# Scores of pairs 2 to 20 from zero-padded copies of Q, and V of ten tiles ahead of K

### What does this kernel compute?

```python
q, k, v = ln(x) @ Wq.T, ln(x) @ Wk.T, ln(x) @ Wv.T
scores = jnp.einsum('bsqhd,bthd->bqhst', qh, kh) / 8.0
a_dot = jnp.einsum('bqhst,bthd->bsqhd', softmax(scores), vh)
sigma_q = elu(q)
a_mem = sigma_q @ memory / (sigma_q @ memory_norm)
x = x + a_dot * (1.0 - w) + a_mem * w          # w = sigmoid(memory_weight)
h = ln(x)
x = x + ((silu(h @ w_gate * s_gate) * (h @ w_up * s_up)) @ w_down * s_down)
```

### What does the change do?

It does five things. Pairs 2 to 20 take their scores by matmuls over all 128 rows: for each head of a pair VectorE copies its 64 rows of Q into a tile whose other 64 rows are zero, so that the other head's rows of K count for nothing. Each of these two matmuls waits for the exponential of its own bank. In the first stage K of the first 512 rows comes after V of ten tiles, the next two after two tiles more each; the loads of K's weights follow later tiles, and VectorE takes moments and normalization of one tile after the other. Projections of the second block's Q come in other pairs, and norms stand within the fill rather than ahead of it. Which of the two banks a fill group takes follows from what is open at that point. The steps of the second normalization shift by a few, which is left out here.

```diff
-Q1_AT = {3: (0,), 5: (1,), 8: (2,), 11: (3,), 14: (4, 5), 15: (6,), 16: (7, 8), 17: (9, 10), 18: (11,), 19: (12, 13),
-         20: (14, 15)}
+Q1_AT = {1: (0,), 2: (1,), 3: (2,), 5: (3,), 8: (4,), 11: (5,), 14: (6, 7), 15: (8,), 16: (9, 10), 17: (11, 12),
+         18: (13,), 19: (14,), 20: (15,)}
...
+PAD = range(2, F_FROM)
...
+        groups = md + f[0:1] + mf[0:2] + f[1:3] + mf[2:4] + f[3:4]
+    elif P == 0:
+        return parts_of(norms + [("q", 1, 0), ("q", 2, 0), ("qn", 1, 0)])
+    else:
+        big = [("q", P + 2, 0)] if P < 14 else []
+        big += [("q", j, 1) for j in js]
+        small = [("qn", js[0], 1)] if len(js) == 2 else []
+        groups = md + big[:1] + mf[0:2] + ls + big[1:] + small + mf[2:4]
+    parts = parts_of(groups)
+    n = len(parts)
+    if P in MEM_AT or P in ELU_AT:
+        return parts_of(norms) + parts
+    for at, norm in reversed(list(zip((3, 7), norms))):
+        parts.insert(at * n // 16, (norm, 0))
+    return parts
...
-KN_AT = {i: (i - 6,) for i in range(6, 14)}
-KN_AT.update({14: (8, 9), 15: (10, 11)})
-SQUARE_AT = {i: (i - 6,) for i in range(6, 14)}
-SQUARE_AT.update({14: (8, 9), 15: (10, 11)})
-PRO_KN = [("kn", m) for m in range(12)]
-
-POST = [("k", 3, 0), ("k", 3, 1), ("k", 3, 2), ("q", 0, 0), ("kn", 12), ("kn", 13), ("k", 3, 3), ("kn", 14), ("qn", 0, 0)]
-Q_FIRST = POST[3:4]
-PAIRS = [pair_groups(P) for P in range(32)]
+KN_AT = {11: (0, 1), 12: (2, 3), 13: (4, 5), 14: (6, 7), 15: (8, 9)}
+SQUARE_AT = KN_AT
+
+MAX_AT = {13: (0, 1), 14: (2, 3), 15: (4, 5)}
+PRO_KN = [("kn", m) for m in range(10)]
+
+POST = [("kn", 10), ("kn", 11), ("k", 3, 0), ("k", 3, 1), ("k", 3, 2), ("q", 0, 0), ("kn", 12), ("kn", 13),
+        ("k", 3, 3), ("kn", 14), ("qn", 0, 0)]
+Q_FIRST = [("q", 0, 0)]
+PARTS = [pair_parts(P) for P in range(32)]
...
+BANK = {}
+BEHIND = {}
+_last = [None, None]
+for _g, _c in (parts_of(PRO_KN + [g for g in POST if g[0] in ("kn", "qn")]) + [x for p in PARTS for x in p]
+               + parts_of(FFN_ORDER)):
+    if _c == 0:
+
+        _open = [b for b in range(2) if _last[b] and _last[b][1] < group_size(_last[b][0]) - 1]
+        _b = 1 - _open[0] if _open else min(range(2), key=lambda b: -1 if _last[b] is None else GI[_last[b][0]])
+        BANK[_g] = _b
+        BEHIND[_g] = _last[_b][0] if _last[_b] else None
+        _last[_b] = [_g, 0]
+    else:
+        _last[BANK[_g]][1] = _c
...
+K_AFTER = {9: 0, 11: 1, 13: 2}
 KV = []
 for _i in range(16):
     KV.append(("v", _i))
-    if _i % 4 == 0 and _i > 0:
-        KV += [("k", _i // 4 - 1, kc) for kc in range(4)]
+    if _i in K_AFTER:
+        KV += [("k", K_AFTER[_i], kc) for kc in range(4)]
...
+        qpad = [[fused[:, 4 + 2 * p + h, :] for h in range(2)] for p in range(2)]
...
-                if c == 0 and gi >= 2:
-                    t.wait_ge(S["ffree"], gi - 1)
+                if c == 0 and BEHIND[key]:
+                    t.wait_ge(S["ffree"], GI[BEHIND[key]] + 1)
...
-                if k == 0 and P >= 1:
+                if k == 0 and P in PAD:
+                    t.wait_ge(S["qpad"], 2 * PAD.index(P) + 2)
+                elif k == 0 and P >= 1:
                     t.wait_ge(S["ffree"], GI["q", P % 16, P // 16] + 1)
+                if P in PAD:
+                    for h in range(2):
+                        t.wait_ge(S["ex"], 2 * n - 3 + h)
+                        ins = t.matmul(sbank[2 * (n % 2) + h][:], k_fm[:, kc, k * 128:(k + 1) * 128],
+                                       qpad[P % 2][h], start=True, stop=True)
+                    ins.then_inc(S["sc"], 1)
+                    return
...
-                if i % 4 == 0:
+                if i in K_AFTER:
                     for kc in range(4):
-                        project_k(i // 4 - 1, kc)
+                        project_k(K_AFTER[i], kc)
...
+            def q_pad(P):
+
+                b, j = divmod(P, 16)
+                if P == PAD[0]:
+                    v.wait_ge(S["qzero"], 4)
+                else:
+                    v.wait_ge(S["sc"], 16 * (P - 1))
+                v.wait_ge(S["ffree"], GI["q", j, b] + 1)
+                for h in range(2):
+                    v.tensor_copy(qpad[P % 2][h][64 * h:64 * h + 64, :],
+                                  qs[b][64 * h:64 * h + 64, j, :]).then_inc(S["qpad"], 1)
...
-            moments(1)
-            normalize(1)
-            moments(2)
-            for i in range(2, 16):
-                if i < 15:
-                    moments(i + 1)
+            for i in range(1, 16):
+                moments(i)
                 normalize(i)
-                if i >= 8:
-                    evacuate(("kn", i - 8))
+                for m in MAX_AT.get(i, ()):
+                    evacuate(("kn", m))
                 for m in SQUARE_AT.get(i, ()):
                     k_square(m)
...
+            v.wait_ge(S["kv"], len(KV))
+            for p in range(2):
+                for h in range(2):
+                    v.memset(qpad[p][h][64 - 64 * h:128 - 64 * h, :], 0.0).then_inc(S["qzero"], 1)
...
+                    if k == 14 and P + 1 in PAD:
+                        q_pad(P + 1)
...
             root(0)
+            a.wait_ge(S["mw"], 16)
+            a.activation(wcol[:, 0:1], mw_s[:], AF.Sigmoid).then_inc(S["wcol"], 1)
+            a.activation(stat[:, 1, 6:7], epsc[:], AF.Sqrt)
             for i in range(16):
-                if i < 15:
+                if 0 < i < 15:
                     root(i + 1)
                 tile_out(i)
+                if i == 0:
+                    root(1)
...
-                g.wait_ge(S["apply"], kc + 1)
+                g.wait_ge(S["apply"], kc + 4)
                 g.dma_start(out=wk[:, kc, :], in_=wkt_d[kc], single_packet=True).then_inc(S["wk%d" % kc], 16)
-            g.wait_ge(S["apply"], 6)
+            g.wait_ge(S["apply"], 10)
...
-                    y.wait_ge(S["wv3"], 16)
+                    y.wait_ge(S["wv2"], 16)
```

More of the change, by code:

```diff
@@ L27 @@
     "ring0", "ring1", "ring2", "ring3",
-    "bn", "sqrt", "apply", "tr", "trev", "kv", "kvfree", "ksq", "qsq", "vinit", "wcol", "csu",
+    "bn", "sqrt", "apply", "tr", "trev", "qpad", "qzero", "kv", "kvfree", "ksq", "qsq", "vinit", "wcol", "csu",
     "fdone", "ffree", "bias", "sc", "ex", "av", "avfree", "num", "rcp", "pt", "padd", "stat",
@@ L37 @@
 LS_AT = 17
-LN2_STEPS = {18: (9, 11, 13, 15), 19: (2, 8, 9, 11, 13, 15), 20: (2, 8, 9, 11, 13, 15)}
+LN2_STEPS = {18: (3, 8, 9, 11, 13), 19: (3, 8, 9, 11, 13), 20: (2, 3, 8, 9, 11, 13)}
 LN2_AT = {16 * P + k: c for c, (P, k) in enumerate((P, k) for P, ks in LN2_STEPS.items() for k in ks)}
-Q1_AT = {3: (0,), 5: (1,), 8: (2,), 11: (3,), 14: (4, 5), 15: (6,), 16: (7, 8), 17: (9, 10), 18: (11,), 19: (12, 13),
-         20: (14, 15)}
+Q1_AT = {1: (0,), 2: (1,), 3: (2,), 5: (3,), 8: (4,), 11: (5,), 14: (6, 7), 15: (8,), 16: (9, 10), 17: (11, 12),
+         18: (13,), 19: (14,), 20: (15,)}
 F_FROM = 21
@@ L50, with parts_of, pair_parts @@
 V_LN = 28
+PAD = range(2, F_FROM)
 def group_size(key):
     return {"q": 16, "g": 16, "u": 16, "d": 16, "md": 4, "mf": 4}.get(key[0], 1)
-def pair_groups(P):
+def parts_of(groups):
+    return [(g, c) for g in groups for c in range(group_size(g))]
+def pair_parts(P):
     m = MEM_AT.get(P)
@@ L61, in pair_groups @@
     ls = [("ls", 0, 0), ("ls", 0, 1)] if P == LS_AT else []
-    before = Q1_AT.get(P - 1, ())
     norms = [("qn", P + 1, 0)] if 1 <= P <= 14 else [("kn", 15)] if P == 0 else []
-    norms += [("qn", j, 1) for j in before[-1:]]
+    norms += [("qn", j, 1) for j in Q1_AT.get(P - 1, ())[-1:]]
+    js = Q1_AT.get(P, ())
     if P >= F_FROM:
@@ L88, in ffn_groups @@
     return out
-KN_AT = {i: (i - 6,) for i in range(6, 14)}
-KN_AT.update({14: (8, 9), 15: (10, 11)})
-SQUARE_AT = {i: (i - 6,) for i in range(6, 14)}
-SQUARE_AT.update({14: (8, 9), 15: (10, 11)})
-PRO_KN = [("kn", m) for m in range(12)]
-POST = [("k", 3, 0), ("k", 3, 1), ("k", 3, 2), ("q", 0, 0), ("kn", 12), ("kn", 13), ("k", 3, 3), ("kn", 14), ("qn", 0, 0)]
-Q_FIRST = POST[3:4]
-PAIRS = [pair_groups(P) for P in range(32)]
+KN_AT = {11: (0, 1), 12: (2, 3), 13: (4, 5), 14: (6, 7), 15: (8, 9)}
[6 more added lines that the diff above has]
+PARTS = [pair_parts(P) for P in range(32)]
+PAIRS = [[g for g, c in p if c == group_size(g) - 1] for p in PARTS]
 FFN = [ffn_groups(0), ffn_groups(1)]
@@ L109, with steps_of @@
 MI = {m: i for i, m in enumerate(MEM_AT.values())}
-def steps_of(groups):
-    parts = [(g, c) for g in groups for c in range(group_size(g))]
+def steps_of(parts):
     n = len(parts)
     return [parts[k * n // 16:(k + 1) * n // 16] for k in range(16)]
-FILL = [steps_of(p) for p in PAIRS]
+FILL = [steps_of(p) for p in PARTS]
+FILL[0] = ([PARTS[0][0:8], PARTS[0][8:17]] + [PARTS[0][17 + k * 17 // 12:17 + (k + 1) * 17 // 12] for k in range(12)]
+           + [[], []])
+BANK = {}
[11 more added lines that the diff above has]
+        _last[BANK[_g]][1] = _c
 DONE = [[g for g, c in FILL[P][k] if c == group_size(g) - 1] for P in range(32) for k in range(16)]
```

(54 more changed lines are left out.)

### Where does the old version spend its time?

One profiled execution on the slowest core, in us unless ns is written; L12 is line 12 of the kernel. 1 busy time (PEld: TensorE's weight loads), 2 busy tenths in 40 slices (PEclk: granted clock), 3 DMA queues, 4 the chain that ended last, 5 costly groups with the idle time before them and its releaser, 6 DMA issues.

```text
span 2153.2 us, 30094 instructions; the slowest of 8 cores (2138.8 to 2153.2 us)
## 1 busy us (share of the span) xinstructions
PE 2062.7 (96%) x9688; PEld 855.9 (40%) x9688; DVE 804.8 (37%) x1338; ACT 786.4 (37%) x1276; POOL 505.9 (23%) x656
## 2 busy tenths in 40 slices
PE   3898999999999999999999999999999999999999
PEld 1443222223223333334444444444444444444444
DVE  5542456576686344353352122222222222222222
ACT  2334989999887777670100100000100100000100
POOL 0000216445422534444111111111111111111111
PEclk9999999999999999999999999999999999999999
DMA  8533211122213222223444444456444444444446
GB/s 201 155 85 95 37 33 30 30 40 70 50 30 118 69 79 79 69 79 139 146 151 152 156 147 156 150 178 208 149 157 149 154 153 151 156 149 155 151 153 195
DMA packets 73555, 258.65 MB, mean 120 GB/s; under 512 B 8512, under 2 KB 8768, under 8 KB 71360
## 3 DMA queue, kind: packets, MB, share of 16 engines
q0 software_dynamic: 61344, 222.98, 34.2%
q1 hardware_dynamic: 12064, 33.76, 4.5%
HBM read 169.29 MB, written 8.39 MB: 83 GB/s over the span
## 4 chain that ended last, share of the span: by engine, by line
PE 85%; DVE 6%; ACT 4%; issue 3%; DMA 2%; DVEq 0%; ACTq 0%; POOL 0%; SPq 0%; POOLq 0%
PE pf L339 66%; PE pav L368 9%; PE ps L357 6%; ACT et L734 3%; PE ps L284 3%; PE ps L274 2%; DMA ring<-x 1%; DMA q<-wvt 1%; DVE bst L433 1%; DVE rm L503 1%; DVE qm L499 1%; DVE q L491 0%; PE pav L262 0%; DVE et L447 0%; DVE bias_s L472 0%
## 5 line engine op out<-in xcount | busy, mean ns | idle before, releaser
L339 PE MATMUL pf<-q,ring 128*128 128x512 bf16 x4096 | 897.6, 380 | 4.3 <-DVE q L595 2.6
L734 ACT ACTIVATE et<-ps,bias_s 128x512 bf16<-128x512 f32 x1024 | 621.5, 706 | 125.4 <-PE ps L359 119.6
L339 PEld LDWEIGHTS pf<-q,ring 128*128 128x128 bf16 x4096 | 399.7, 98 | 492.1 <-issue 13.5
L702 ACT ACTIVATE th<-pf,sg_s 128x512 f32<-128x512 f32 x128 | 88.1, 688 | 1038.0 <-PE pf L339 1037.9
L770 POOL DMA_DIRECT2D ring<-wf x384 | 204.6, 533 | 1072.8 <-PE pf L339 1055.1
L339 PE MATMUL pf<-fused,ring 128*128 128x512 bf16 x2048 | 447.3, 379 | 0.3 <-DVE tm L510 0.3
L339 PEld LDWEIGHTS pf<-fused,ring 128*128 128x128 bf16 x2048 | 200.0, 98 | 242.9 <-issue 2.4
L368 PE MATMUL pav<-et,v_tm 128*128 128x512 bf16 x1024 | 285.5, 381 | 4.1 <-DVE fused L550 3.3
L525 DVE SCALAR_TENSOR_TENSOR sqb<-th,pf 128x512 bf16<-128x512 f32 x128 | 88.0, 687 | 432.8 <-ACT th L702 432.6
L357 PE MATMUL ps<-q,k_fm 64*128 64x512 bf16 x512 | 185.5, 385 | 23.9 <-ACT et L734 22.9
L532 DVE SCALAR_TENSOR_TENSOR fused<-pf,su_s,sqb 128x512 bf16<-128x512 f32 x128 | 96.1, 750 | 275.0 <-PE pf L339 274.6
(11 more groups left out here) (103 smaller groups left out, 1077.0 us busy)
## 6 DMA issues: line engine op xcount, KB each, us to landing
ring<-wf POOLq DMA_DIRECT2D x384, 512.0 KB, 3.4
ring<-wqt POOLq DMA_DIRECT2D x32, 512.0 KB, 5.2
ring<-x SPq DMA_DIRECT2D x11, 1024.0 KB, 8.9
q<-x SPq DMA_DIRECT2D x5, 1024.0 KB, 6.2
x1a<-xt SPq DMA_DIRECT2D x1, 4096.0 KB, 15.9
x1b<-xt SPq DMA_DIRECT2D x2, 2048.0 KB, 9.7
yt<-x1a SPq DMA_DIRECT2D x16, 256.0 KB, 4.1
yt<-x1b SPq DMA_DIRECT2D x16, 256.0 KB, 4.0
```

What stands on the lines that cost most here:

```text
L339: ins = t.matmul(bank, w, rhs, start=(c == 0), stop=(c == n - 1))
L702: a.activation(th[:], fbank[GI[key] % 2][:], AF.Tanh, scale=sg_s[:, 16 * qt + it:16 * qt + it + 1]).then_inc(S["th"], 1)
L734: a.activation(et[:, (2 * n + s) % 10, :], sbank[2 * (n % 2) + s][:], AF.Exp, bias=bias_s[:, 2 * P + s:2 * P + s + 1], scale=0.125).then_i ...
```

### How long did it take before?

| | |
|---|---|
| median of three runs | 2154.11 us |
| the profiled execution, its time | 2154.99 us |
| its span on the slowest core (2138.8 to 2153.2 over the eight) | 2153.2 us |
| TensorE matmul busy | 2062.7 us (96%) |
| VectorE, ScalarE, GpSimd busy | 804.8 (37%), 786.4 (37%), 505.9 us (23%) |
| window 40 to 60 us | TensorE busy 15.69 us, granted clock 0.83, DMA engines 0.99 busy, 249 GB/s |
| window 80 to 100 us | TensorE busy 18.69 us, DMA engines 0.29 busy, 106 GB/s |
| first score matmul | at 184.59 us |
| window 400 to 500 us (early pairs) | TensorE busy 95.03 us, ScalarE 91.72, VectorE 60.93 |
| window 600 to 700 us | TensorE busy 92.59 us, ScalarE 79.44, VectorE 74.40 |
| window 1200 to 1300 us (last stage) | TensorE busy 100.00 us with 465 matmuls, ScalarE 6.87 |
| exponential, 128x512, x1024 | mean 706 ns |
| VectorE's cast of a Q tile, 128x512, x31 | mean 675 ns |

### What was predicted before the run?

First stage bound by TensorE's waits for x; in pairs 2 to 20 TensorE and ScalarE both over 90% busy. 2154 - 6 (first stage) - 5 (spread) + 1 (scores) = 2144 us, range 2129 to 2157.

### Did it help?

New time over old: 0.993, so faster.

The changed kernel takes 2139.47 us against 2154.43 us, a ratio of 0.993 with an interval of 0.991 to 0.9949: 15 us faster. Executions in which a die ran at a lowered clock are left out of every time here; the profiled one had cores 0 to 3 lowered (0.927 to 0.939), so its rows come from core 6, on the other die, and are set beside core 6 of the kernel before.

What follows compares the result with a forecast made beforehand.

Steps and rivals of the forecast that it cites:

- The scores cost the same: Pairs 2 to 20: two half-array scores take 0.43 us, two whole-array matmuls also 0.43; about 1 us over 304 steps.
- the way to a slower kernel: VectorE's 38 new copies delay evacuations, 0.7 us in each of 19 pairs, first-stage gain cancelled: 2162 us; slower, chance 0.12.
- The scores' waiting for one bank each: Score matmuls, each waiting for its own bank: named among the changes of spread expected to give back 5 us together.
- The first stage saves 6 of 14 us: Between 32 and 60 us: two waits for x, 22.7 us, could shrink by some 14; K's weights and VectorE leave 6.
- The spread gives back 5 of 17.4 us: Moved Q projections, norms inside the fill and one-bank waits return 5 us of the scores' 17.4 us wait for exponentials.

### Why was the prediction right, and where it was not?

The time was forecast at 2144 us with 2129 to 2157, faster, and 2139.5 was measured, 15 us less than before instead of 10. The main cause of the gain is the new spread of the fill between the score matmuls: with the old fill put back alone the changed kernel took 2150.1 us, 10.7 of the 15 us (10.6 by the pair times, each taken from a pair's first score to the next pair's). The first stage gave about 5. The scores by the whole array, the title of the change, gave nothing: beside the new fill they cost some 3 us, beside the old one 0.5. Counted from the kernel before, it is 5 from the first stage, 0.5 lost by the scores and 10.7 from the fill. That the forecast came within 5 us is partly luck: the fill gave twice its term, and part of that was lost again on VectorE, which the sum had left out.

**The scores cost the same: right, by the right reason, as far as TensorE goes.** The prediction took a pair of half-array scores as 0.43 us, since it overlaps but leaves a gap on both sides, and two whole-array matmuls as 0.43 too. A step of two scores, two matmuls of fill and two with V takes 1.29 us before and after. What it left out of the sum was VectorE: with the scores by halves in all pairs the kernel took 2136.2 us, and pairs 18 and 19 fell from 21.0 and 20.7 to 19.06 us. The copies into the padded tiles wait there behind chunks of the second normalization, and the next pair's scores wait for the copies, 3.3 us in two waits. The prediction named this as the way to a slower kernel, at 0.7 us in each of 19 pairs; it happened at two pair starts, where VectorE is over 85% busy. With the old fill the whole-array scores cost only 0.5 us by the pair times; that those pairs waited for other things already is likely but not shown. The scores' waiting for one bank each, instead of two, did not carry the gain either: with halves every score waits for both banks again, and the kernel was faster.

**The first stage saves 6 of 14 us: right in kind and size.** The prediction let two waits for x, 22.7 us, shrink by 14, and took off most of that for K's weights, which must still land, and for VectorE's serial work. With the old first stage put back the kernel took 2145.4 us and the first score came at 179.8 instead of 174.2 us. K's weights do come back as a wait, 14 us for one tile at 58 us; before it VectorE's moments and normalization paced the tiles, one each 5.1 us.

**The spread gives back 5 of 17.4 us: the step that failed, by its size and by its reason.** It was worth 10.7, and the prediction read it off one row, the scores' wait for exponentials. That row fell by about what was forecast, from 17.4 to 13.6 us, so the rest of the gain lay outside it: the row began at 220 us and left out pair 0 and the start of pair 1, it holds no waits for VectorE, and no term stood for the clock. Three parts of the new fill were undone one by one:

- Pair 0's order, 5.3 us, which the prediction didn't mention. While the first exponentials wait for their bound, a number that VectorE works out from the norms, TensorE has only fill to do for about 4 us. With the fill spread evenly it idled 2.66 us, its clock stood at the lower level for 6.8 us or more on every core, and pair 0 took 27.3 us instead of 23.5. Pair 1 took 22.9 instead of 21.0 for another reason: the norm for it then ends pair 0's fill, its bound comes late, and ScalarE waits 2.77 us for it.
- The projections of Q in other pairs and the earlier second normalization, 3.4 us together, but nothing each: 2139.5 us with Q alone put back, 2139.7 with the normalization alone, 2142.9 with both. Q moved from pairs 19 and 20 to 1 and 2, and the prediction expected the time to come from this. But an early pair with one group (one such projection) takes 19.06 us, the time of its 32 exponentials, and one with two takes 21.0 to 21.4, so a group costs 2 us in either place. It pays only where the late pairs are crowded: with both put back the feed-forward's first gate waits 3.3 us for the normalization.
- Norms within the fill instead of ahead of it, 2.3 us: with them ahead (2141.8 us), pairs 2 to 4 took 5.6 us more, because VectorE computes a bound before it empties the attention banks, and pairs 8 and 11 2.3 less.

By the total times these add up to 11.0, near the 10.7 of the whole old fill. That is no proof that nothing else counts: by the pair times, without what the clock adds from core to core, they are 5.6, 3.8 and 3.6, or 13.0 against 10.6, so the parts overlap.

What isn't settled: the exact share of the first stage (3 us by the ratios, 6 by the times), because the kernel before itself differed by 3.6 us from one group of measurements to another; its parts, V ahead of K, the later weights and the order on VectorE, were not undone one by one. The new choice of banks was undone only together with the rest of the fill. How much of the gain of pair 0 and of pairs 17 to 21 is the clock's can be said only from the cores that differ in it: some 2.5 of the 127.8 us in pairs 17 to 21 before, and 1.3 us for 3.4 us at the lower level in pair 0. That padded scores cost most where VectorE is crowded is shown in pairs 18 and 19 alone; the 0.3 to 0.5 us more in pairs 9, 12 and 15 stays unexplained.

### What carries over to other kernels?

Before packing or unpacking the array, read a whole step from one score to the next: two half-array matmuls between whole-array ones took 0.43 us, as long as two whole-array ones, because each change between halves and whole cost 0.1 us. When two engines share a loop at over 90%, moving a piece of work to another iteration mostly moves its time along, here 2 us a group; look for the places where an engine has nothing at all to do, such as the first iteration, and put the work there. Let what the next iteration's first instruction needs be ready before that iteration starts. Two retimings that each seem to do nothing may hold each other up, so undo them together too.

### What did the runs show of the hardware?

With pair 0's fill spread evenly TensorE waited 0.94, 0.85 and 2.66 us within 7 us, with few matmuls between (core 6), and its granted clock fell from its upper level, 2.4 GHz, to the lower one, 1.2 GHz, there before the longest of these waits. It fell after the first scores of pair 0 on all 24 cores of the three kernels that spread this fill evenly, for 6.8 us or more. In the kernels with much fill at the start of pair 0 it fell there on 22 of 48 cores, for 3.4 us each time: after the same waits of 0.94 and 0.87 us it stood in the changed kernel on cores 6 and 7, where pair 0 took 23.5 us, and fell on core 5, where it took 24.7. So the same stretch of the same kernel can keep the clock or lose it, and the fill made the loss rarer and shorter; what decides it on a core no run here shows. The Trainium skill, "TensorE: Matmul & The Clock Gate", What's actually happening, tells of a clock that is slow by default and released by activity; the trace agrees as far as the mean granted clocks of 0.68 with the sparse start and 1.00 with the dense one go.
